# Mamba scan: the inputs of 11 of 32 units made in turned layout by ScalarE and TensorE, and 14 C products on GpSimd

### What is the reference?

```python
delta = softplus(dt @ dt_w.T + dt_b)             # per token and channel (384 channels)
def step(hst, ins):
    d_t, B_t, C_t, u_t = ins
    dA = exp(d_t[..., None] * A)                 # decay; 16 states
    hst = dA * hst + (d_t * u_t)[..., None] * B_t[:, None, :]
    y = einsum('bds,bs->bd', hst, C_t)
```

### What was edited?

Units 9, 11, ... 29 become "turned". du is transposed once for each direction in three blocks of 96 tokens (`turn_du`, copied out by `keep_duT`), together with the B rows, so that B becomes a scale per partition; for a turned unit ScalarE multiplies by it in three activations of 96x384 (`times_b`), and TensorE transposes the product back, nine blocks, into the unit's PSUM slot (`turn_back`), where the scan reads it. The decays of a turned unit go to one of two SBUF buffers. GpSimd makes inputs for the other 21 units alone. The pooled units are 1, 4 and the even ones from 6 to 28. The second direction's delta moves from PSUM to SBUF.

```diff
+TURNED_UNITS = range(9, 2 * N_STATE - 1, 2)
+TURN_AT = (3, 12)
...
-        delta1 = free[:, 0:YCOLS].rearrange("p (k t) -> p k t", t=TOK)
+        raw1 = free[:, 0:YCOLS].rearrange("p (k t) -> p k t", t=TOK)
...
-        pooled = [n for n in range(UNITS - POOL_LAG) if n % 3 == 1]
+        turned = list(TURNED_UNITS)
+        plain = [n for n in range(UNITS) if n not in turned]
+        pooled = [n for n in range(UNITS - POOL_LAG) if (n % 3 == 1 if n < 5 else n % 2 == 0)]
...
+        def slot(n):
+
+            at = BANK % TP if n in turned else 0
+            return hs[n % HS_RING][:, at:at + YCOLS]
...
# TensorE
+            def turn_du(d, t):
+
+                if t == 0:
+                    pe.wait_ge(du_done, DT if d == 0 else DIR1)
...
+                else:
+                    pe.wait_ge(duT_done, TILES * d + t)
+                bank, at = free_banks[0], slice(t * TP, (t + 1) * TP)
+                for k in range(DT):
+                    pe.transpose(bank[0:TP, k * P:(k + 1) * P], du[d][:, k, at], ident[:])
+                rows = slice(B_ROW, B_ROW + N_STATE)
+                pe.transpose(bank[0:TP, D_INNER:D_INNER + N_STATE], dbl[d][rows, at], ident[rows, rows]).then_inc(du_turned, 1)
+
+            def turn_back(n):
+
+                j = turned.index(n)
+                pe.wait_ge(scaled, j + 1)
+                if n - HS_RING in pooled:
+                    pe.wait_ge(scan_done, n - HS_RING + 1)
+                else:
+                    pe.wait_ge(c_done, own.index(n - HS_RING) + 1)
+                for k in range(DT):
+                    for t in range(TILES):
+                        a = k * TOK + t * TP
+                        last = pe.transpose(slot(n)[:, a:a + TP], buT[j % 2][:, t, k * P:(k + 1) * P], ident[0:TP, 0:TP])
+                last.then_inc(bu_back, 1)
...
             for n in range(UNITS):
+                if n + HS_RING in turned:
+                    turn_back(n + HS_RING)
                 if n - POOL_LAG in pooled:
                     total_pooled(n - POOL_LAG)
                 if n in own:
...
+                for d in range(2):
+                    if 0 <= n - TURN_AT[d] < TILES:
+                        turn_du(d, n - TURN_AT[d])
...
# ScalarE
             def decays(n):
...
-                if n - HS_RING in pooled:
+                if n in turned:
+                    if turned.index(n) >= 2:
+                        act.wait_ge(scan_done, turned[turned.index(n) - 2] + 1)
+                elif n - HS_RING in pooled:
                     act.wait_ge(scan_done, n - HS_RING + 1)
...
+            def keep_duT(d, t):
+                act.wait_ge(du_turned, TILES * d + t + 1)
+                act.activation(duT[d][:, t, :], free_banks[0][0:TP, 0:D_INNER + N_STATE], ACT.Copy).then_inc(duT_done, 1)
+
+            def times_b(n):
+                (d, s), j = divmod(n, S), turned.index(n)
+                act.wait_ge(duT_done, TILES * (d + 1))
+                if j >= 2:
+                    act.wait_ge(bu_back, j - 1)
+                for t in range(TILES):
+                    last = act.activation(buT[j % 2][:, t, :], duT[d][:, t, 0:D_INNER], ACT.Copy,
+                                          scale=duT[d][:, t, D_INNER + s:D_INNER + s + 1])
+                last.then_inc(scaled, 1)
...
                     other_parts()
                 if n == 10:
                     other_softplus()
+                for d in range(2):
+                    if 0 <= n - TURN_AT[d] - 2 < TILES:
+                        keep_duT(d, n - TURN_AT[d] - 2)
+                if n + 1 in turned:
+                    times_b(n + 1)
...
# GpSimd: the input product only "if n in plain"; its ring of four and the B rows count plain units
...
# VectorE
             def scan(n):
                 dve.wait_ge(decay_done, n + 1)
-                dve.wait_ge(bu_done, n + 1)
-                x, a = flat(bu[n % RING]), hs[n % HS_RING][:, 0:YCOLS]
-                o = a
+                o = slot(n)
+                if n in turned:
+                    j = turned.index(n)
+                    dve.wait_ge(bu_back, j + 1)
+                    x, a = o, flat(decay[j % 2])
+                else:
+                    i = plain.index(n)
+                    dve.wait_ge(bu_done, i + 1)
+                    x, a = flat(bu[i % RING]), o
```

More of the change, by code:

```diff
@@ L846, in mamba @@
         u, du = ([m.sb(f"{n}{d}", [P, DT, TOK]) for d in range(2)] for n in ("u", "du"))
-        delta, log1 = m.sb("delta", [P, DT, TOK]), m.sb("log1", [P, DT, TOK])
+        delta, delta1 = m.sb("delta", [P, DT, TOK]), m.sb("delta1", [P, DT, TOK])
+        duT = [m.sb(f"duT{d}", [TP, TILES, D_INNER + N_STATE]) for d in range(2)]
+        buT, decay = ([m.sb(f"{n}{v}", shape) for v in range(2)]
+                          for n, shape in (("buT", [TP, TILES, D_INNER]), ("decay", [P, DT, TOK])))
         far = m.sb("far", [P, IMGS])
@@ L876, in mamba @@
         cp_done, sum_p_done, first_bu, first_decay = m.sems("cp_done sum_p_done first_bu first_decay")
+        du_turned, duT_done, scaled, bu_back = m.sems("du_turned duT_done scaled bu_back")
         def flat(t):
@@ L907, in load_b @@
             def load_b(n):
[L908 to L912, removed]
+                (d, s), i = divmod(n, S), plain.index(n)
+                if i >= ROW_RING:
+                    sp.wait_ge(bu_done, i - ROW_RING + 1)
+                sp.dma_start(b_row[i % ROW_RING][:], bcD[d, s].partition_broadcast(P)).then_inc(b_in[i % ROW_RING], 16)
             def load_c(n):
@@ L926, in _ @@
                     store(1)
-                if n < UNITS:
+                if n in plain:
                     load_b(n)
@@ L963, in dt_ @@
                     pe.wait_ge(x_copied, 2)
+                    pe.wait_ge(duT_done, TILES)
                 for k in range(DT):
@@ L986, in other_conv @@
                 conv(1, k, free_banks[k % 2]).then_inc(item_mm, 1)
+            def turn_du(d, t):
+                if t == 0:
+                    pe.wait_ge(du_done, DT if d == 0 else DIR1)
+                    if d == 0:
+                        pe.wait_ge(item_copied, 1 + DT)
+                    else:
+                        pe.wait_ge(delta_sum, DIR1)
+                    pe.wait_ge(x_copied, d + 1)
+                else:
[17 more added lines that the diff above has]
+                last.then_inc(bu_back, 1)
             def skips(d):
@@ L1089, in other_parts @@
                 act.wait_ge(dt_mm, DIR1)
-                act.activation(flat(log1), free[:, 0:YCOLS], ACT.Abs).then_inc(abs_done, 1)
+                act.activation(flat(delta1), free[:, 0:YCOLS], ACT.Abs).then_inc(abs_done, 1)
             def other_softplus():
                 act.wait_ge(abs_done, DIR1)
-                act.activation(log1[:], log1[:], ACT.Exp, scale=-1.0).then_inc(exp_done, 1)
+                act.activation(delta1[:], delta1[:], ACT.Exp, scale=-1.0).then_inc(exp_done, 1)
                 act.wait_ge(exp_done, DIR1)
-                act.activation(log1[:], log1[:], ACT.Ln, bias=1.0).then_inc(ln_done, 1)
+                act.activation(delta1[:], delta1[:], ACT.Ln, bias=1.0).then_inc(ln_done, 1)
             def decays(n):
@@ L1110, in decays @@
                         last.then_inc(first_decay, 1)
-                    out = kept[1][:, k, :] if n == 0 else hs[n % HS_RING][:, k * TOK:(k + 1) * TOK]
+                    if n in turned:
+                        out = decay[turned.index(n) % 2][:, k, :]
+                    else:
+                        out = kept[1][:, k, :] if n == 0 else slot(n)[:, k * TOK:(k + 1) * TOK]
                     last = act.activation(out, (delta, delta1)[d][:, k, :], ACT.Exp, scale=a_neg[:, k, s:s + 1])
                 last.then_inc(decay_done, 1)
+            def keep_duT(d, t):
[10 more added lines that the diff above has]
+                last.then_inc(scaled, 1)
             act.wait_ge(*W.ready)
@@ L1177, in _ @@
                 d, s = divmod(n, S)
[L1178 to L1183, removed]
+                if n in plain:
+                    i = plain.index(n)
+                    pool.wait_ge(du_done, DT if d == 0 else DIR1)
+                    pool.wait_ge(b_in[i % ROW_RING], 16 * (i // ROW_RING + 1))
+                    if i >= RING:
+                        pool.wait_ge(scan_done, plain[i - RING] + 1)
+                    pool.tensor_tensor(bu[i % RING][:], du[d][:], b_row[i % ROW_RING][:].unsqueeze(1).to_broadcast([P, DT, TOK]),
+                                       ALU.mult).then_inc(bu_done, 1)
                 if n - POOL_LAG in pooled:
@@ L1210, in other_steps @@
                 dve.wait_ge(ln_done, DIR1)
-                dve.scalar_tensor_tensor(out=delta1, in0=delta1, scalar=0.0, in1=log1[:], op0=ALU.max, op1=ALU.add
+                dve.scalar_tensor_tensor(out=delta1[:], in0=raw1, scalar=0.0, in1=delta1[:], op0=ALU.max, op1=ALU.add
                                          ).then_inc(delta_sum, 1)
                 dve.wait_ge(delta_sum, DIR1)
```

(4 more changed lines are left out.)

### What does the profiler show before the change?

How to read it: one execution, slowest core, us unless ns; L and a number is a source line. 1 busy time by engine, 2 the same in 40 slices (tenths; PEclk the granted TensorE clock), 3 DMA queues, 4 the chain that set the end, 5 groups by cost and what they waited for, 6 DMA issues and landing times. The chain is left out here.

```text
span 340.5 us, 4448 instructions; the slowest of 8 cores (334.4 to 340.5 us)
## 1 busy us (share of the span) xinstructions
PE 288.0 (85%) x1557; PEld 203.1 (60%) x1557; DVE 242.6 (71%) x401; ACT 160.2 (47%) x323; POOL 132.8 (39%) x86
## 2 busy tenths in 40 slices
PE   8896999999799867949666667987989899999697
PEld 7453668687666633514222236666868767886476
DVE  0867999981434799999999985587340479548873
ACT  2858994800055595835545541713234132445230
POOL 0000347540022899989999911611030044001100
PEclk9979899999996799996999999997878999999999
DMA  7876920000005899586899000000000000000000
GB/s 148 189 177 168 223 62 27 25 15 0 0 2 49 199 256 235 122 193 124 121 220 227 8 0 2 0 3 0 2 1 0 0 2 0 3 2 0 2 0 26
DMA packets 19021, 24.12 MB, mean 71 GB/s; under 512 B 4579, under 2 KB 16878, under 8 KB 18904
## 3 DMA queue, kind: packets, MB, share of 16 engines
q1 hardware_dynamic: 19000, 23.84, 31.5%
HBM read 23.50 MB, written 0.33 MB: 70 GB/s over the span
## 5 line engine op out<-in xcount | busy, mean ns | idle before, releaser
L1182 POOL TENSOR_TENSOR mb_bu<-mb_du,mb_b_row 128x864 f32<-128x864 f32 x31 | 63.0, 2062 | 2.6 <-DMA mb_b_row<-bc_scratch 1.6
L999 PE MATMUL mb_ps_y<-mb_prod,ident 128*128 128x512 f32 (+1 forms) x88 | 39.0, 567 | 24.3 <-DVE mb_prod L1239 24.2
L428 PE MATMUL tok_ring<-tok_wts,tok_stem_pt 120*96 120x288 f32 (+1 forms) x160 | 43.7, 428 | 3.9 <-DVE tok_wts L676 3.7
L999 PEld LDWEIGHTS mb_ps_y<-mb_prod,ident 128*128 128x128 f32 x88 | 15.9, 198 | 46.2 <-DVE mb_prod L1239 34.4
L595 POOL TENSOR_TENSOR tok_wts<-tok_wts,tok_coords_b 96x576 f32<-96x576 f32 x7 | 22.0, 3144 | 49.2 <-DVE tok_wts L670 49.2
L1231 DVE TENSOR_TENSOR_SCAN mb_hs<-mb_hs,mb_bu 128x864 f32<-128x864 f32 x21 | 40.9, 1946 | 0.0
L428 PEld LDWEIGHTS tok_ring<-tok_wts,tok_stem_pt 120*96 120x96 f32 (+1 forms) x160 | 26.4, 171 | 18.3 <-issue 5.2
L1112 ACT ACTIVATE mb_hs<-mb_free,mb_a_neg 128x288 f32<-128x288 f32 x48 | 20.1, 474 | 21.6 <-DVE mb_prod L1239 18.6
L1112 ACT ACTIVATE mb_hs<-mb_delta,mb_a_neg 128x288 f32<-128x288 f32 x45 | 20.2, 493 | 12.3 <-DVE mb_prod L1239 10.0
L544 ACT ACTIVATE tok_wts<-tok_coords_b,tok_pix_xy 120x576 f32<-120x576 f32 x35 | 24.7, 773 | 0.0
L1239 DVE TENSOR_TENSOR mb_prod<-mb_hs,mb_c_row 128x864 f32<-128x864 f32 x22 | 23.3, 1057 | 0.8
(11 more groups left out here) (349 smaller groups left out, 573.7 us busy)
## 6 DMA issues: line engine op xcount, KB each, us to landing
mb_b_row<-bc_scratch SPq DMA_DIRECT2D x32, 144.0 KB, 7.6
mb_c_row<-bc_scratch SPq DMA_DIRECT2D x32, 144.0 KB, 7.5
tok_coords_b<-offset_scratch SPq DMA_DIRECT2D x7, 540.0 KB, 8.0
w_exp_w<-in_e_w SPq DMA_DIRECT2D x6, 384.0 KB
tok_w_dcn<-in_dcn_w SPq DMA_DIRECT2D x1, 1152.0 KB, 9.9
w_mlp_w<-in_ffn_w SPq DMA_DIRECT2D x2, 576.0 KB
tok_patches<-in_patches SPq DMA_DIRECT2D x6, 168.0 KB, 4.7
w_inp_w<-in_in_w SPq DMA_DIRECT2D x1, 576.0 KB
```

The source lines that it names most:

```text
L428: return pe.matmul(ps_smp[n % 2][h][:, 0:HALF_SMP], stem_pt[0:rows, n, k, :], wts[n % HAT_RING][0:rows, k, h * HALF_SMP:(h + 1) * HALF_SMP ...
L999: last = pe.matmul(ps_y[:, at_cols], ident[:], flat(x)[:, at_cols], start=n == 0, stop=n == UNITS - 1)
L1182: pool.tensor_tensor(bu[n % RING][:], du[d][:], b_row[n % ROW_RING][:].unsqueeze(1).to_broadcast([P, DT, TOK]), ALU.mult).then_inc(bu_done, 1)
```

### How long did it take before?

| what | value |
|---|---|
| median of 3 runs | 341.46 us (341.44 to 342.06) |
| the profiled execution, its own time | 341.82 us |
| its slowest core, span of the profile | 340.5 us |
| spans of the other cores | 334.4 to 335.4 us, and 340.2 us on core 0 |
| busy over the span: PE, DVE, ACT, POOL | 288.0, 242.6, 160.2, 132.8 us |
| the scans and C products of Mamba | 112.6 to 203.1 us |
| busy in 118.2 to 142 us: PE, DVE, ACT, POOL | 19.08, 23.18, 17.52, 23.80 of 23.80 us |
| TensorE's mean granted clock, 118.2 to 150 us | 1.00 |
| the same, 150 to 158 us | 0.68 |

### What was predicted before the run?

VectorE's string of scans and C products was taken to set the end from 118 to 203 us. Moved products -3.9 us, unit 11 and second-direction copies +2.8: -1.1 from 341.5, giving 340.3 us; range 337.7 to 343.0.

### Faster or slower?

The kernel now needs 1.6% more time.

The changed kernel takes 347.11 us (345.37 to 347.19), the kernel before 341.45 us (341.27 to 342.06) on the same chip. The ratio is 1.0155, 95% interval 1.0116 to 1.0195: it is slower by 5.7 us, where 340.3 us were forecast.

A forecast was written before the change was run, and what follows sets the result against it.

The forecast's parts named there:

- the copies of the turned inputs of the second direction: Around units 15 to 17, copying out the second direction's turned inputs was to cost some 0.7 us more.
- The wait ahead of unit 11: Second direction's softplus work shares ScalarE with two scalings and their decays, so decays 11 end about 2.1 us late.
- The gain of the moved products: Four of VectorE's 22 C products go to GpSimd, at 0.97 us each: -3.9 us.
- The steady pairs: From unit 9, a pair takes VectorE about 4.85 us and ScalarE 4.35, so most pairs fit, barely.
- the strongest way to slower: Scalings of 0.65 us and slower-clocked transposes eat pair slack: 0.4 us in ten pairs, +4.0, 344.3 us; slower overall 0.23.
- a turning back that starts at 3.2 us and takes 1.0: One unit's nine transposes on TensorE, timed from the scan that released ScalarE, done near 4.4 us, ahead of 4.85.

### Why was the forecast wrong?

The forecast was 340.3 us, 1.1 us faster; the kernel came out 5.7 us slower. The step that failed is the one that put the copies of the turned inputs of the second direction at "some 0.7 us more around units 15 to 17". The waits there are 5.1 us (3.47, 1.40 and 0.26 ahead of scans 16, 17 and 19 on a core that nothing else disturbed), and they are the main cause: with the same work in another order, two PSUM banks for these blocks and the third block ahead of the turning back of unit 15, the waits ahead of scans 16 and 17 all but vanished and the median Mamba stretch (first scan to gating, on VectorE) fell from 96.45 to 91.85 us, to what it was before the change (92.0).

Without that chain the change would still not have gained 1.1 us. With the other order there remain, on the same kind of core, waits of 0.51, 1.20 and 0.68 us ahead of scans 9, 11 and 15 and 1.36 us of a product that got slower: 3.75 us, against 3.9 us for the four moved products.

- **What was missed in that step.** It counted ScalarE's added work, three copies of 0.48 us, and not who waits for whom. The three blocks went through one PSUM bank, so each had to be copied out by ScalarE before TensorE could make the next; each engine took its part at a fixed place among the units. On TensorE the second block stood behind the turning back of unit 15, which itself waited for ScalarE, and behind two C sums; on ScalarE its copy stood ahead of decays 16. ScalarE sat idle for 5.75 us on the slowest core, with VectorE behind it. It was a chain through two in-order engines, not a load, and none of the ways to slower that the forecast named was this one.
- **The clock was a part, not the main cause.** After 4.4 us of idle time TensorE ran at its lower level, 1.2 GHz (granted clock 0.50 from 163 to 168 us), and a sum's first products took 3.14 us in place of 1.6. The Trainium skill, "TensorE: Matmul & The Clock Gate", section "What's actually happening", has the throttled state as the default that activity releases; the trace agrees. With idle TensorE filled by 20 products these sums took 1.6 us and the wait ahead of scan 16 fell from 3.5 to 1.84 us; from scan 12 to scan 20 that saved 1.5 us (24.70 to 23.18), where the other order saved 4.65 (to 20.05) although TensorE was still at the lower clock in it. By the slowest core's time the two runs are alike (344.66 us against 343.93 and 344.66); the waits are what tells them apart.
- **The product du of the second direction, not in the forecast at all,** took 2.34 to 2.42 us where it took 1.06 before. The change moved delta from PSUM to SBUF, so both of its inputs are in SBUF, and GpSimd's input product was under way when it started. Made to wait until that was over, it took 1.06 us. This is 1.36 us, at no gain. The Trainium skill, "SBUF — State Buffer", section "Who interferes with whom", says that a VectorE instruction with two SBUF inputs contends with a GpSimd instruction that reads SBUF, and that the order of issue decides who is kept out; the trace agrees (GpSimd began at 154.35 and ended at 156.38 us, the product, begun at 154.88, ended at 157.30).
- **The wait ahead of unit 11** was forecast at 2.1 us and measured 1.2 to 1.8. The cause that was named, ScalarE's softplus, is only half of it: with the softplus put behind decays 11 these ended 1.8 to 1.9 us ahead of the scan, and it still waited 1.4 to 1.8 us for TensorE, which had two sums, the first of them at the lower clock, and the skip products ahead of turning that unit back.
- **The gain of the moved products was right,** as far as one run shows. Four C products at 0.97 us are 3.9 us: with ten on GpSimd again and the two banks kept, the stretch grew by 4.8 us, of which 3.9 are left once the two largest side effects are taken off.
- **The steady pairs were right, and so the strongest way to slower, 0.4 us of waiting in each of ten pairs, was wrong.** A pair of units was put at 4.85 us and takes 4.81, without idle time from unit 21 on; scalings take 0.60 us each but follow each other at 0.5 (1.61 for three), nine transposes 0.91 at full clock and up to 1.70 at the lower one. The slower outcome came not from the pairs but from the stretch where the second direction is set up.
- **Two slips of arithmetic** change nothing: 341.46 less 1.1 is 340.4 and not 340.3 us, and a turning back that starts at 3.2 us and takes 1.0 is done at 4.2 and not 4.4.
- **Outside of Mamba** all cores of the changed kernel take 131.2 to 131.4 us from the gating product to the end, with a granted clock of 0.94 from 240 to 270 us; five cores of the kernel before take 130.0 to 130.2, with 1.00. That is about 1.2 us, and no term of the sum stood for it. Why it is so was not tested. It came back to 130.1 to 130.2 us on seven of the eight cores of the run with two banks.

Since the time is that of the slowest core, the order that cured the waits did not bring the kernel back to 341.4 us: it measured 1.0092 of the kernel before (1.0064 to 1.0120). Seven of its cores took 333.7 to 335.8 us; the eighth had a Mamba stretch of 94.5 and 135.9 us behind it, with a granted clock of 0.81 from 240 to 270 us. What makes a single core's clock fall to 0.81 there is open. Nor does the slowest core's difference of 5.7 us show the cause by itself: in the profiles it is made up of +2.5 us ahead of the stretch, +7.4 in it and -4.6 behind it, because the slowest core before was one with such a fall and the slowest after was not.

### What carries over to other kernels?

When a setup is passed through one buffer between two in-order engines, write down for each piece what stands ahead of it in both programs, and follow the chain; the added busy time says nothing of it. Here a second buffer together with a place ahead of what waits for the other engine removed the waits; which of the two was needed is not known. When an operand is moved from PSUM to SBUF, look which VectorE instructions now have both inputs there while GpSimd is at work.

### What did the hardware show beyond that?

One product of VectorE, 128x864 with both inputs in SBUF, took 2.34 to 2.42 us beside a GpSimd product and 1.06 us behind it, on every core, while C products with one input in PSUM took 1.06 us beside GpSimd throughout.

One or two cores among eight can lose some 6 us after Mamba (135.9 to 136.1 us against 130.1, with the same code and data sizes) while TensorE's granted clock is 0.81 to 0.86 from 240 to 270 us and 1.00 on their neighbours. Which core it is changes: core 5 before, core 2 with two banks, cores 2 and 5 with the softplus put later. In one execution of the kernel before no core did: all eight took 334.0 to 335.3 us and the kernel 336.61 us, 4.8 us under its usual median.
